# A first block that prepares weights: MLP splits beside the second block's tiles, and units two at a time

### What is the reference?

```python
# x: 4 x 1024 x 512; all float32
xn = _layernorm(x)
x = x + attn(xn) + ghost(xn)
# attn: mLSTM layer, 8 heads (q and k 32 wide, v 64 wide)
h_in = _rmsnorm(xn, norm1_w)
q, k, v = h_in @ wq, h_in @ wk, h_in @ wv          # by head
o_pre = h_in @ w_og
i_pre, f_pre = soft_cap(h_in @ w_ig + b_ig), soft_cap(h_in @ w_fg + b_fg)
Fcum = cumsum(log_sigmoid(f_pre))
Dmat = where(causal, Fcum[s] - Fcum[t] + i_pre[t], -inf); m = max(Dmat)
C = (q @ k.T / sqrt(dqk)) * exp(Dmat - m)
h = (C / maximum(abs(sum(C)), exp(-m))) @ v
h_out = sigmoid(o_pre) * (h * rsqrt(mean(h*h) + EPS) * mh_w)
x1 = xn + h_out @ w_out
h2 = _rmsnorm(x1, norm2_w)
attn = x1 + (silu(h2 @ w_gate) * (h2 @ w_up)) @ w_down      # 2048 wide
# ghost: weights are lut[index], 1376 wide
ghost = (silu(xn @ gate.T) * (xn @ up.T)) @ down.T
```

### Which lines change?

Three things are moved. The first block's units are issued two at a time: exponents and scores of unit u+1 before values of unit u, with second buffers (`first_rows`) and two accumulator banks; normalization comes one step later, the next block's x is normalized into its own buffer and transposed between the units, and the last transposes, the output projection, x1 and h2 go into the second block's front. The MLP weights are loaded, split and stored one tile at a time beside the second block's tiles, gate/up and down with semaphores of their own, and the first block's tiles read the split parts where they were made. In every block all four transposes of the next x come before the last-but-one down product, and the last down product goes behind the gate logits of the next front. Two of h2's scalings go behind the tile's product, and in the tail the first lookup step (and its wait for reloaded weights) goes behind the first tile's product.

```diff
+class FirstAhead(Steps):
...
+    def of(self, at, k, name):
+        if not isinstance(at[0], int) or at != (0, 0):
+            return Steps.of(self, at, k, name)
+        i, n, e = self.names.index(name), len(self.names), self.early
+        if i < e:
+            return self.credit + i + 1 + (e + (k - 1) * n if k else 0)
+        return self.credit + e + k * n + (e if k + 1 < self.per_pass else 0) + i - e + 1
...
+        def raw_part(m):
+            raw = raw_mlp[:, m % 4, :] if m >= 2 else raw_gu[:, :, :].rearrange("p a n -> p (a n)")[:, 0:3 * D]
+            return raw.rearrange("p (g n) -> p g n", g=3)
+        def pick(at, u, even, odd):
+            return odd if here(at, FIRST) and u % 2 else even
+        def xt_bank(at, i):
+            return AB[i % 2] if here(at, PRE) else ACC[2 + i % 2] if here(at, FIRST) else (B, A, GB, UB)[i]
+        def ho_bank(at, i):
+            return A if not here(at, FIRST) else GB if i < NB - 1 else ACC[3]
...
# SyncE
-            def store_mlp(m):
+            def store_gu(m):
                 z = m % 2
-                sp.wait_ge(mlp_lo, m + 1)
...
+                sp.wait_ge(mlp_lo[0], m + 1)
+                sp.dma_start(mlp_parts[m, :, 0:4 * D], W3[:, z, 0:2, :, :].rearrange("p g z n -> p (g z n)").bitcast(f32))\
+                    .then_inc(st_gu[z], 16)
...
-            load_mlp(0)
-            load_mlp(1)
...
-            for m in range(1, NM):
-                store_mlp(m)
-            for z in range(2):
-                sp.wait_ge(st_parts[z], 16 * (NM // 2))
-            load_gu(MLP, FIRST, 0)
+            wait(sp, vec_ln, FIRST, 0, f"xn{NB - 1}")
+            load_mlp(0)
...
+            sp.wait_ge(mlp_lo[1], 1)
+            load_mlp(1)
+            sp.wait_ge(st_vo, 64)
+            wait(sp, pe_o, SECOND, NB - 1)
+            for m in (2, 3, 4):
+                load_mlp(m)
...
                 for t in range(NM):
+                    if here(at, SECOND):
+                        store_gu(t)
+                        if t:
+                            store_dn(t - 1)
+                        if 2 <= t and t + 3 < NM:
+                            load_mlp(t + 3)
+                    elif t + 1 < NM:
...
+                if here(at, SECOND):
+                    store_dn(NM - 1)
+                    reload_vo(1)
+                    reload_vo(2)
+                    for z in range(2):
+                        sp.wait_ge(st_gu[z], 16 * NM // 2)
+                        sp.wait_ge(st_dn[z], 16 * NM // 2)
+                    load_gu(MLP, at, 0)
...
# TensorE
             def gate(of, at, t, act, stage=None):
                 z = slot(of, at, t)
-                pe.wait_ge(ld_gu[z], loads(of, at, t))
+                if of is MLP and here(at, FIRST):
+                    pe.wait_ge(mlp_lo[0], t + 1)
+                else:
+                    pe.wait_ge(ld_gu[z], loads(of, at, t))
...
# front(at), TensorE
+                if not isinstance(at[0], int):
+                    down(MLP, previous(previous(at)), NM - 1, NM - 1)
                 proj(at, 0)
...
                 proj(at, 1)
+                if here(at, SECOND):
+                    ho_T(FIRST, NB - 1)
                 q_k_T(at, 0)
+                proj(at, 2)
                 if here(at, SECOND):
                     for i in range(NB):
-                        h2_T(FIRST, i)
-                proj(at, 2)
+                        out_proj(FIRST, i)
...
                 for n in range(5, 9):
                     proj(at, n)
+                    if n == 6 and here(at, SECOND):
+                        for i in range(NB):
+                            h2_T(FIRST, i)
...
# tiles(at), TensorE
                     if stage and t == NM - 1:
-                        x_T(at, 0, XN[1 - at[1]])
-                        x_T(at, 1, XN[1 - at[1]])
+                        for i in range(NB):
+                            x_T(at, i, XN[1 - at[1]])
                     if t:
                         down(MLP, mb, t - 1, NM - 1)
...
-                if stage:
-                    x_T(at, 2, XN[1 - at[1]])
-                    x_T(at, 3, XN[1 - at[1]])
-                    down(MLP, mb, NM - 1, NM - 1)
...
# first block, TensorE
+            unit_1(FIRST, 0)
             for u in range(UNITS):
-                unit_1(FIRST, u)
+                if u + 1 < UNITS:
+                    unit_1(FIRST, u + 1)
                 unit_2(FIRST, u)
                 unit_3(FIRST, u)
-                if u in (2, 4, 6):
+                if u in (3, 5, 7):
                     ho_T(FIRST, u // 2 - 1)
...
+                if u in (4, 5):
+                    for i in (0, 1):
+                        x_T(FIRST, 2 * (u - 4) + i, xn_first)
             front(SECOND)
             tiles(SECOND)
...
+            down(MLP, (BATCH, -2), NM - 1, NM - 1)
             tiles(TAIL)
...
# ScalarE
+            def mlp_hi_(m, part):
                 z = m % 2
+                act.wait_ge(ld_mlp[raw_slot(m)], raw_loads(m))
                 if m >= 2:
+                    act.wait_ge((st_gu, st_dn)[part][z], 16 * (m // 2))
+                    wait(act, (MLP.up, MLP.down)[part], FIRST, m - 2)
+                kinds = slice(2, 3) if part else slice(0, 2)
+                act.activation(W3[:, z, kinds, 0, :], raw_part(m)[:, kinds, :], ACT.Copy).then_inc(mlp_hi[part], 1)
...
                 for t in range(NM):
+                    if t:
+                        hid(MLP, mb, t - 1)
+                        if here(at, SECOND) and t >= 2:
+                            mlp_hi_(t, 1)
+                    tanh(MLP, mb, t, stage)
                     if stage and t < UNITS:
+                        unit(at, t)
+                    if here(at, SECOND) and 1 <= t < NM - 1:
+                        mlp_hi_(t + 1, 0)
...
# VectorE, first block
+            def units_first():
+                at = FIRST
+                clear_state(at)
+                unit_1(at, 0)
+                for u in range(UNITS):
+                    if u + 1 < UNITS:
+                        unit_1(at, u + 1)
+                    weights(at, u)
+                    if u in (2, 4, 6):
+                        norm_1(at, u // 2 - 1)
+                    if u in (3, 5, 7):
+                        norm_2(at, u // 2 - 1)
+                    unit_2(at, u)
+                    unit_3(at, u)
+                    if u == 1:
+                        ln_stats(at, x_raw, 1, 16)
+                    if u == 2:
+                        ln_square(at)
+                    if u == 3:
+                        ln_apply(at, xn_first, 1, x_raw)
+                    if u in (4, 6):
+                        ho_T(at, u // 2 - 2)
+                    if u in (5, 6):
+                        for i in (0, 1):
+                            x_T(at, 2 * (u - 5) + i)
+                norm_1(at, NB - 1)
+                ho_T(at, NB - 2)
+                norm_2(at, NB - 1)
...
# front(SECOND), VectorE: ho_T, x1_, h2_ of the first block before the scans, h2_scale and h2_lo behind them
...
# tiles(at), VectorE, t == 10
-                            h2_scale(at, 2)
                             h2_lo(at, 1)
-                            h2_scale(at, 3)
-                            h2_lo(at, 2)
-                            h2_lo(at, 3)
...
+                    product(MLP, mb, t)
+                    if not stage and t == 0:
+                        for z in range(2):
+                            dve.wait_ge(ld_vo[z], 32 + 32 * HALVES * (BATCH - 1))
+                        bit_0(at, 0)
+                    if stage and t == 10:
+                        h2_scale(at, 2)
+                        h2_scale(at, 3)
+                        h2_lo(at, 2)
+                        h2_lo(at, 3)
...
# GpSimd, tiles(at)
+                        if here(at, SECOND) and 1 <= t < NM - 1:
+                            mlp_lo_(t + 1, 0)
                         if t in (1, 3, 5):
+                            mx_(at, t // 2 + 1)
+                        if here(at, SECOND) and t >= 2:
+                            mlp_lo_(t, 1)
```

More of the change, by code:

```diff
@@ L162, in program @@
         raw_dn = sb("raw_dn", [P, D])
+        with nc.sbuf_tensor("first_rows", [P, 8, D], f32) as first_rows:
+            pass
         W3 = sb("gud", [P, 2, 3, 2, D], f32r)
         XN = [sb(f"xn_{i}", [P, NB, D]) for i in range(2)]
[L166 to L169, removed]
+        XH = [[sb(f"act{i}_{s}", [P, KT, TOK], f32r) for s in ("hi", "lo")] for i in range(2)]
         th = sb("th", [P, TOK])
@@ L295, in program @@
         pe_o = Steps(sem("pe_o"), NB, ["done"])
-        pe_unit = Steps(sem("pe_unit"), UNITS, ["exponents", "scores", "values", "state"], credit=1)
+        pe_unit = FirstAhead(sem("pe_unit"), UNITS, ["exponents", "scores", "values", "state"], 2, credit=1)
         pe_hoT = Steps(sem("pe_hoT"), NB, ["done"])
@@ L718, in unit_1 @@
                     wait(pe, act_o, at, NB - 1)
+                elif here(at, FIRST):
+                    if u >= 2:
```

(37 more changed lines are left out.)

589 lines of the change are left out of this document (300 added, 289 removed).

### What does the profiler show before the change?

One profiled execution on the slowest core, in us unless ns is written; L12 is line 12 of the kernel. 1 busy time (PEld: TensorE's weight loads), 2 busy tenths in 40 slices (PEclk: granted clock), 3 DMA queues, 4 the chain that ended last, 5 costly groups with the idle time before them and its releaser, 6 DMA issues. The chain is left out here.

```text
span 2607.3 us, 32285 instructions
## 1 busy us (share of the span) xinstructions
PE 2458.7 (94%) x11024; PEld 1986.6 (76%) x11024; DVE 1270.9 (49%) x2185; ACT 914.5 (35%) x1667; POOL 605.7 (23%) x498
## 2 busy tenths in 40 slices
PE   6565999999999999999999999989999999999998
PEld 5344787877777777787777777768888888888887
DVE  5552563577477467557746746754322222222222
ACT  5313212444445353544444535346211111111111
POOL 4532221222122122222213212222111111111111
PEclk9568999999999999999999999999999999999999
DMA  5534645246445544724644554476687678767865
GB/s 219 205 142 148 243 154 198 98 157 234 158 148 190 205 144 161 290 96 159 230 161 143 198 202 145 160 285 224 220 288 272 242 261 290 256 239 278 284 213 199
DMA packets 117333, 530.32 MB, mean 203 GB/s; under 512 B 11280, under 2 KB 11280, under 8 KB 80304
## 3 DMA queue, kind: packets, MB, share of 16 engines
q1 hardware_dynamic: 110544, 515.86, 55.9%
q10 hardware_dynamic: 6624, 12.32, 1.6%
HBM read 440.46 MB, written 87.69 MB: 203 GB/s over the span
## 5 line engine op out<-in xcount | busy, mean ns | idle before, releaser
L1814 POOL TENSOR_TENSOR hidden_lo<-hm,hidden_hi 128x512 fp32r<-128x512 f32 x216 | 287.4, 1331 | 1360.7 <-ACT hidden_hi L972 1360.7
L664 PE MATMUL gate_bank<-act_hi,gud 128*128 128x512 f32 x1728 | 580.2, 397 | 17.1 <-DMA gud<-mlp_parts 9.0
L664 PE MATMUL up_bank<-act_hi,gud 128*128 128x512 f32 x1728 | 591.9, 404 | 0.0
L664 PE MATMUL acc<-gud,hidden_hi 128*128 128x512 f32 x1728 | 541.2, 395 | 16.8 <-POOL hidden_lo L1814 16.8
L1384 DVE SCALAR_TENSOR_TENSOR th<-th,gate_bank 128x512 f32<-128x512 f32 x216 | 147.9, 685 | 516.2 <-ACT th L967 516.2
L664 PEld LDWEIGHTS gate_bank<-act_hi,gud 128*128 128x128 f32 x1728 | 326.5, 189 | 85.4 <-issue 17.9
L664 PEld LDWEIGHTS up_bank<-act_hi,gud 128*128 128x128 f32 x1728 | 324.9, 188 | 79.2 <-issue 13.5
L664 PEld LDWEIGHTS acc<-gud,hidden_hi 128*128 128x128 f32 x1728 | 318.6, 188 | 83.4 <-issue 12.2
L972 ACT ACTIVATE hidden_hi<-hm 128x512 fp32r<-128x512 f32 x216 | 135.9, 629 | 697.9 <-PE acc L664 694.8
L664 PE MATMUL gate_bank<-act_lo,gud 128*128 128x512 f32 x864 | 338.2, 391 | 0.0
L664 PE MATMUL acc<-gud,hidden_lo 128*128 128x512 f32 x864 | 337.6, 391 | 0.0
(11 more groups left out here) (243 smaller groups left out, 3009.1 us busy)
## 6 DMA issues: line engine op xcount, KB each, us to landing
gud<-mlp_parts SPq DMA_DIRECT2D x128, 1024.0 KB, 5.1
gud<-ghost_parts SPq DMA_DIRECT2D x88, 1024.0 KB, 5.7
gud<-mlp_parts SPq DMA_DIRECT2D x128, 512.0 KB, 3.8
gud<-ghost_parts SPq DMA_DIRECT2D x88, 512.0 KB, 4.6
mlp_parts<-gud SPq DMA_DIRECT2D x16, 1536.0 KB, 6.0
ghost_parts<-look_w SPq DMA_DIRECT2D x35, 512.0 KB, 4.2
vo_w_hi<-vo_parts SPq DMA_DIRECT2D x12, 1024.0 KB, 5.9
vo_w_lo<-vo_parts SPq DMA_DIRECT2D x12, 1024.0 KB, 9.8
```

Source lines behind the costliest of these rows:

```text
L664: mm = pe.matmul(dst, l[a], r[c], start=first and k == 0 and n == 0, stop=last and k == len(lhs) - 1 and n == 2)
L1814: pool.tensor_tensor(HH[1][:], hm[:], HH[0][:].bitcast(f32), ALU.subtract).then_inc(of.low.sem, 1)
```

### How fast was the old version?

| | |
|---|---|
| time, median of 3 (range) | 2609.22 us (2608.56 to 2611.22) |
| profiled execution: time, span | 2609.44 us, 2607.3 us |
| mean granted TensorE clock | 0.973 |
| TensorE busy over the span | 94% |
| TensorE busy, 0 to 68.5 us | 46.5 us |
| VectorE, ScalarE, GpSimd busy over the span | 49%, 35%, 23% |
| first `tanh` of an MLP tile on ScalarE | starts at 267.1 us |

### What was predicted before the run?

It took the start as what the change touches: until the second block's tiles TensorE idles and waits for others. Sum: 2609 - 30 - 12 + 8 - 8 - 8 = 2559 us; predicted 2558 us, range 2530 to 2585 us.

### Did it help?

New time over old: 0.9727, so faster.

| | before | after |
|---|---|---|
| time, median (range, executions) | 2610.22 us (2608.56 to 2611.59, 4) | 2539.28 us (2534.05 to 2543.37, 4) |
| profiled execution: time, span | 2609.44 us, 2607.3 us | 2543.37 us, 2541.6 us |
| first `tanh` of an MLP tile starts | 267.1 us | 193.8 us |
| the same of the sixteenth tile | 425.6 us | 359.9 us |
| of the seventeenth (first of the next sixteen) | 479.3 us | 412.0 us |

The ratio is 0.9727, with a 95% interval of 0.9708 to 0.9747: 71 us less. The profiled execution after the change is the slowest of its four, so the two traces show 65.7 us of it.

A forecast was written before the change was run, and what follows sets the result against it.

The forecast's parts named there:

- the two terms of the start: Kernel start before the second block's tiles: 30 us less in the first block's stretch, 12 us less in the second front.
- the terms for the later blocks and the tail: Later blocks: 8 us less waiting of down products for hidden_lo; tail: its wait of 8.2 us for VectorE's gate goes.
- The slow case: Second block's tiles paced by load, split, stores, release, 5 us more each; two-unit scheme saves only 15 us: 2630 us.
- The first block's stretch: First block's units and output projection: two units at a time hide exponents, mask and scores; projection moves behind; 30 us less.
- The second block's front: Loses some 31 us of idle time, takes on output projection (about 11 us), x1 and h2: 12 us less.
- The splits beside the second block's tiles: Second block's sixteen tiles: gate products wait for fresh splits and stores share GpSimd's queue, 8 us more.
- The later blocks: Down products' waits for hidden_lo, 14.6 us in 13 times, lose some 8 us.
- The tail's one wait of 8.2 us for VectorE: Tail: wait for VectorE's gate goes as the wait for reloaded weights moves behind the first product; 8 us less.

### Why was the prediction partly right?

The prediction was 2558 us, in a range of 2530 to 2585 us; measured were 2539.28 us, 71 us less than before and not 52. The direction and the place were right, the two terms of the start were too small by 31 us together, and the terms for the later blocks and the tail, 8 us each, named gains that were paid back or did not come. These errors have opposite signs: with the start alone put right the sum would have been about 2528 us, outside the range, so that the measured time lies within it is in part luck. The slow case's 2630 us does not follow from its own terms either: 5 us more for each of sixteen tiles and 15 us less saved come to 2646 to 2654 us.

**The main cause.** The time fell because the start of the kernel became shorter by 73.3 us: the first MLP tile's `tanh` starts at 193.8 us instead of 267.1. It is made up of 2.7 us ahead of the first unit's exponent, 45.9 us from there to the second block's gate logits, and 24.7 us in the second block's front. The largest single cause is that the splits of the MLP weights, with their loads and stores, left the start: with fourteen of the sixteen splits left out of the kernel before, the first tile came at 222.8 us, 44.3 us earlier, of which 36.2 us lay in the second block's front (78.3 us down to 42.1, logits to first tile; TensorE's idle time there fell from 29.4 to 0.7 us, and its busy time by 7.4 us at the higher clock). The other 29.0 us belong to the rest of the change. Put back alone in the changed kernel, the block's end (last head transpose, output projection, x1, h2) cost 10.2 us at the first tile and the units one at a time 6.2 us. The remaining 12.6 us were not isolated, and the savings need not add; among what differs is that x is normalized and transposed between the units and no longer behind them.

**The first block's stretch, estimated 30 us shorter because two units at a time would hide each other's chain: the term was too small.** From the start of the units' first exponent to the second front's logits it was 117.3 us (71.5 to 188.8) and became 71.4 us (68.8 to 140.2), 46 us shorter. I credited this to the pairing, which alone gave 6.2 us. The step that failed was reading the stretch as one unit chain: in the kernel before 39.4 us of it (149.4 to 188.8) came behind the last unit's exponent, and that serial end is 18.5 us now; the units themselves, first to last exponent, went from 77.9 to 52.9 us. Pairing brought the last exponent 14.6 us forward, and 8.4 us of that were lost again in the work that waits behind it. Leaving the splits out of the kernel before took only 8.1 us off everything ahead of the second front; in the changed kernel, split work put back between the paired units cost 14.5 us, because the exponents' operand stood behind it in GpSimd's queue.

**The second block's front, estimated 12 us shorter: the term was too small.** It went from 78.3 to 53.6 us, 24.7 us less. The mechanism was as said, waits for raw weights and the first load out, output projection in (with the first block's end put in front of it, this front was 11.3 us shorter). I allowed 8 us more for VectorE's x1 and h2 ahead of the row scans, and these cost nothing to be seen: TensorE was busy 58.5 of 60.0 us. I also counted only idle time. The granted clock had been 0.82 in that front, that is, partly at the lower of its two levels, 1.2 GHz, and is 1.00 with TensorE busy nearly throughout; without the splits the same matmuls took 41.4 us there instead of 48.9.

**The splits beside the second block's tiles, estimated at 8 us: right in size.** The sixteen tiles went from 158.5 to 166.1 us, 7.6 us more. That the size was met is luck, for it is not the stores or the gate products' wait for a fresh split, as I had said: none of TensorE's 5.1 us of idle time in these tiles is a wait of a gate product. 4.9 of the 7.6 us fall between the starts of the eleventh and the twelfth tile. GpSimd's and TensorE's timelines there:

```profile
314.04 3.75 POOL L1920 TENSOR_TENSOR gud<-raw_mlp,gud 128x512 fp32r<-128x512 f32 x3 [5.01 <-ACT gud L1078]
...
317.74 0.54 POOL L1887 TENSOR_TENSOR rs<-ve,half_pow 128x1 f32<-128x1 f32 x1
318.32 0.49 DVE L1502 TENSOR_SCALAR ex<-xn,rs 128x512 f32<-128x512 f32 x1 [3.59 <-POOL rs L1887]
318.72 0.68 DVE L1512 TENSOR_TENSOR ct<-bank_a,n 128x512 f32<-128x512 f32 x1
...
319.55 0.90 PE L752 MATMUL bank_a<-ident,ex 128*128 128x128 f32 x4 [3.12 <-DVE ct L1512]
320.10 1.20 PE L717 MATMUL acc<-gud,hidden_hi 128*128 128x512 f32 x2
```

A root of one column, 0.54 us, stands behind a split of 3.75 us; VectorE idles 3.59 us for it and TensorE 3.12 us for VectorE. Behind the gap a pair of matmuls takes 1.20 us, where 0.62 us is usual: the clock fell to its lower level for 3.4 us as well. The fault is one long job ahead of a short one that others wait for, the same that cost 14.5 us when split work was put between the paired units. The splits also slow VectorE, whose 168 instructions in these tiles took 99.2 us instead of 88.2; what that adds to the other 2.7 us was not isolated.

**The later blocks, estimated 8 us shorter by smaller waits for the low half of the hidden tile (`hidden_lo`): failed, the sum is nil.** The waits of the down products did shrink, from 13.3 to 9.9 us (300 to 1700 us in both traces), and each front that no branch precedes gained 1.6 us, four times. The tiles of the six later blocks gained 3.8 us together, which stayed when the last down product was put back. The two fronts behind the loop's backward branch lost 2.7 and 5.0 us, and the way into the tail 2.5 us. The step that failed is that nothing was put down for the loop's branch. In TensorE's sequencer it took 6.88 and 8.09 us instead of 3.82 and 3.35 us, with 3.2 us of matmuls queued to bridge it; TensorE idled 3.9 and 5.2 us instead of 1.2 and 0.7 us, and the clock was at its lower level for 3.4 and 6.8 us around the end of those gaps. With the last down product and two transposes put back the branches took 3.85 and 3.34 us, and the kernel took 2538.11 us, the same as the changed one within its spread: that part of the change brings nothing. Why the branch is longer in the new order stays open. In the eight long branches of the runs the DMA engines were full when the branch began and a 16 KB instruction fetch started no sooner than 2.7 us into it; in the eight short ones they were at a share of 0.43 or less and the fetch started after 1.0 to 1.2 us. The wait ahead of the branch always came together with this. The Trainium skill, in "Runtime: NRT & Kernel Launch", section "Instruction fetch mechanics", says that a taken branch whose target is not in the sequencer's window forces a fetch by DMA before execution goes on. The trace agrees: each backward branch ends 1.3 to 2.1 us behind such a fetch, and the branch ahead of the tail, which falls through, took 0.08 us. The Trainium skill, in "Advanced Engine Details and Errata", section "Control Flow Timing", has about 108 ns for a compare-and-branch; here the one not taken took 0.08 us, and for the backward ones the measured 3.3 to 8.1 us decide.

**The tail's one wait of 8.2 us for VectorE, estimated as 8 us shorter: failed.** That wait is gone, but a second limit stood close behind it. In the kernel before, the same gate product's weights, whose load was issued at 1746.53 us, landed at 1752.95 us, only 1.5 us ahead of the end of the wait (1754.49 us). In the changed kernel the load is issued at 1678.77 us, 0.8 us after the tail's first `tanh` instead of 2.9 us, and lands 7.2 us later; the gate product waits 5.4 us for it. The first two tiles of the tail start 13.6 us apart instead of 15.5: 1.9 us won, less than the 2.5 us lost on the way in, where the last hidden tile's low half is waited for 2.21 us instead of 1.25 and the clock fell to its lower level for 3.4 us.

The strongest way to end slower, load, split, store and buffer release pacing the second block's tiles by 5 us each, did not come: apart from four of the sixteen tiles, each starts as far behind the one before it as in the kernel before, to within 0.25 us.

### What carries over to other kernels?

Preparation that must run once is worth putting beside a stretch in which another engine is the limit: moved out of a start in which nothing was full, the splits freed 44 us and cost 7.6 us in their new place. Check the order inside a helper engine's queue, not its busy share: a job of 3.7 us ahead of a short one that the critical engine waits for cost 4.9 us in the changed kernel, and 14.5 us when such jobs stood between the paired units. Before you count a wait as won, look for what lands just behind it: behind the tail's 8.2 us wait a load stood only 1.5 us earlier. And where a loop's branch takes microseconds, read it on its own: a product moved from in front of the branch to behind it won 1.6 us at each plain block border and gave it all back at the loop's ends.

### What did the runs show of the hardware?

- A backward branch of TensorE's sequencer took 3.3 to 4.4 us in eight cases, each with a wait of 1.25 us or more just ahead of its last queued product (two of them in the kernel before without splits, 3.62 and 3.33 us) and the DMA engines not full when it began, and 6.8 to 8.1 us in eight cases without such a wait and with the DMA engines full. When the branch began, the array had 2.8 to 2.9 us of matmuls left in seven of the short cases (4.4 us in the eighth, at the lower clock) and 3.2 us in the long ones. A branch that fell through took 0.08 us.
- The clock can fall behind a short gap, and at the same gap it does so in some cases only. Around the end of the 5.17 us gap at the second backward branch it was at its lower level for 6.8 us, 4.6 us of them with TensorE busy again. Behind a wait of 2.21 us it fell for 3.4 us at three of seven block ends. In the kernel before it did not fall at any of the seven, with waits of 1.25 to 1.34 us.
- While GpSimd runs a split (three subtractions of 128x512, 3.7 us), some VectorE instructions with both inputs in SBUF stand still until one of the subtractions ends: one of 128x8 took 1.18 us instead of 0.17 four times and ended within 0.04 us of GpSimd's instruction. Instructions that read a PSUM bank kept their length (`ar<-bank_a,maskd`: 0.69 us with and without).
- Leaving out 30 us of GpSimd's and 10 us of ScalarE's work and most of the DMA traffic from the stretch of single units shortened it only from 117.3 to 112.2 us (first unit's exponent to the second front's logits): while the units ran one by one, the helpers' work between them cost only 5.1 us.
